# Delta attention: two 128 by 256 matmuls, whose results nobody reads, in front of the inverse's fourth product in the even units

## The diff under test

A new function issues two matmuls, each with 128 stationary columns and 256 moving columns, into `ps_out`; it waits for `oT_ready` of the unit whose `oT` it reads. No instruction reads the result: `gated` has read `ps_out` before `oT_ready` rises, and the next write to the bank is the gate product of the following step. It is called in even steps, between `level_product(C, 3)` and `product_t(D, 4)`.

```diff
+                def keep_clock(E):
+                    pe.wait_ge(sems["oT_ready"], E.n)
+                    for m in range(2):
+                        nc.tensor.matmul(ps_out[:, m * D:(m + 1) * D], oT[0][:, m * P:(m + 1) * P], wo[:, m, :], start=True, stop=True)
+
                 def tensor_step(A, B, C, D, E):
...
                     if C:
                         level_product(C, 3)
+                    if E and E.i == 0:
+                        keep_clock(E)
                     if D:
                         product_t(D, 4)
```

## The program it belongs to

```python
q, k, v = (silu(causal_conv4(x @ W.T)) for W in (Wq, Wk, Wv))      # per head
v_hat = k @ Wsv.T                                                  # a guess of v from k
s     = [l2(v_hat - v), l1(v_hat - v), 1 - cos(v_hat, v)]          # 3 features a token
beta, amp = sigmoid(mlp_b(s)), mlp_a(s)
g     = -exp(A_log) * softplus(k / |k| * amp + dt_bias)            # decay per channel
def step(S, t):                                                    # over 64 tokens
    S = S * exp(g_t)[..., None]
    delta = (v_t - k_t @ S) * beta_t
    S = S + outer(k_t, delta)
    return S, (q_t * scale) @ S
o = rmsnorm(o) * norm_w * sigmoid(x @ Wg1.T @ Wg2.T + bg2)
x = x + o.reshape(B, T, 2048) @ Wo.T
```

## Where the time went without the edit

| what | value |
|---|---|
| median of 3 runs | 7185.52 us (7180.57 to 7192.82) |
| span of the profiled execution | 7185.7 us |
| PE busy | 5916.0 us (82% of the span) |
| DVE busy | 5184.8 us (72%) |
| ACT busy | 3805.8 us (53%) |
| POOL busy | 2830.0 us (39%) |
| the delta attention's regular steps | 2203.48 to 6127.78 us |
| granted clock there | 0.92 |

### One profiled run, no edit

The page is one execution under the profiler, slowest core; times in us unless marked ns, Lnnn a source line. Parts: engine busy times, 40 slices in busy tenths (PEclk is TensorE's granted clock), DMA queues, the critical chain, the costliest instruction groups (busy, mean ns, idle before and its releaser), DMA issues. The chain is left out here.

```text
span 7185.7 us, 200500 instructions
## 1 busy us (share of the span) xinstructions
PE 5916.0 (82%) x69344; PEld 4205.5 (59%) x69345; DVE 5184.8 (72%) x11270; ACT 3805.8 (53%) x7867; POOL 2830.0 (39%) x4799
## 2 busy tenths in 40 slices
PE   6878999779177888988889888988898888688484
PEld 5767888545045656666666666665666666477342
DVE  6967777542357888888888888888888888555564
ACT  2334444212055676766666666666676666477121
POOL 2310000120335555555555555555555555300403
PEclk9979999889588999999999999999999999899597
DMA  1000000112200000000000000000000000000213
GB/s 33 0 17 6 5 5 4 49 53 86 68 15 11 15 14 14 15 13 15 13 15 13 15 13 15 13 15 15 13 15 13 15 13 13 9 12 31 98 62 100
DMA packets 136087, 172.77 MB, mean 24 GB/s; under 512 B 29104, under 2 KB 110096, under 8 KB 135184
## 3 DMA queue, kind: packets, MB, share of 16 engines
q1 hardware_dynamic: 122896, 135.34, 6.2%
q0 software_dynamic: 13056, 35.67, 1.6%
HBM read 128.74 MB, written 42.21 MB: 24 GB/s over the span
## 5 line engine op out<-in xcount | busy, mean ns | idle before, releaser
L2504 DVE TENSOR_TENSOR d_kq<-d_qkv,d_pre 128x512 f32<-128x512 f32 x768 | 527.3, 687 | 150.1 <-issue 146.4
L2469 DVE SCALAR_TENSOR_TENSOR d_y<-d_ps_kv,d_head,d_y 128x504 f32<-128x504 f32 (+2 forms) x768 | 562.0, 732 | 59.2 <-ACT d_y L2684 40.9
L2843 PE MATMUL d_ps_kv<-d_xnT,d_wqkv 128*128 (+1 forms) x1024 | 552.4, 666 | 32.8 <-issue 15.6
L2921 PE MATMUL d_ps_tx<-d_W,d_NT 64*64 64x64 f32 x10240 | 466.4, 234 | 102.1 <-DVE d_W L2552 100.0
L2921 PEld LDWEIGHTS d_ps_tx<-d_W,d_NT 64*64 64x64 f32 x10240 | 378.7, 143 | 263.0 <-issue 256.4
L1587 POOL MEMSET m_earlier<- 128x64 f32 x2 | 0.3, 151 | 1282.1 <-POOLq L3076 1282.1
L2908 PE MATMUL d_ps_level<-d_kq,d_ks 128*64 128x64 f32 x10240 | 494.3, 247 | 1.2 <-ACT d_vT L2648 0.7
L2347 POOL TENSOR_TENSOR d_roots<-d_radicand,d_power 128x20 f32<-128x20 f32 x128 | 459.6, 3591 | 10.0
L2676 ACT COPY d_T<-d_ps_tx 128x128 f32<-128x128 f32 x640 | 171.9, 269 | 515.2 <-PE d_ps_tx L2921 506.3
L2908 PEld LDWEIGHTS d_ps_level<-d_kq,d_ks 128*64 128x64 f32 x10240 | 399.5, 154 | 63.7 <-issue 15.4
L2933 PE MATMUL d_ps_tx<-d_T,d_W 64*64 64x64 f32 x8192 | 373.7, 234 | 59.6 <-ACT d_T L2676 59.6
(11 more groups left out here) (467 smaller groups left out, 16608.7 us busy)
## 6 DMA issues: line engine op xcount, KB each, us to landing
d_wqkv<-in_d_wqkv SPq DMA_DIRECT2D x128, 384.0 KB, 3.1
m_xg<-m_rows_in SPq DMA_DIRECT2D x144, 128.0 KB, 2.0
m_rows_out<-m_ye SPq DMA_DIRECT2D x144, 128.0 KB, 1.7
b_ctx<-in_ctx SPq DMA_DIRECT2D x64, 128.0 KB, 2.0
d_wg<-in_d_wg SPq DMA_DIRECT2D x128, 64.0 KB, 2.6
x_sb<-in_x SPq DMA_DIRECT2D x8, 512.0 KB, 7.5
m_wgu<-in_m_wgu SPq DMA_DIRECT2D x2, 2048.0 KB
out<-x_sb SPq DMA_DIRECT2D x8, 512.0 KB, 3.5
```

The costliest lines, as they stand in the source:

```text
L2469: ins = nc.vector.scalar_tensor_tensor(out3, in3, head[A.i][:, tap:tap + 1], out3, ALU.mult, ALU.add)
L2504: nc.vector.tensor_tensor(dst, src, by, ALU.mult).then_inc(sems["kq_ready"], 1)
L2843: last = nc.tensor.matmul(ps_qkv[j], wqkv[u.i][:, j, kt, :], xnT[:, kt, tokens(u)], start=(kt == 0), stop=(kt == KT - 1))
L2921: last = nc.tensor.matmul(ps_t[rows, j * S:(j + 1) * S], NT[rows, l - 1, j, :], lower_first(W[i][rows, 0, j, :], 2 ** l), start=True, stop ...
```

## A guess before measuring

The prediction took PE's clock fall in every even step, on the chain that sets the step, as the bound: 7185.7 less 61 x 2.66 = 162, plus 8 for three falls left, gives 7032 us; range 7015 to 7115.

## Measured

Faster: a run takes 1.9% less time than it did.

The changed kernel takes 7051.09 us (median of 4 runs, 7044.25 to 7070.32) beside 7189.17 us of the kernel before on the same chip; the ratio is 0.9814 with an interval of 0.9802 to 0.9827. The forecast was 7032, range 7015 to 7115. The profiled execution takes 7050.9 us, 134.8 less than before.

A forecast was written before the change was run, and what follows sets the result against it.

The forecast's parts named there:

- The fall is on the path that sets the step, and costs 2.66 us: Even steps of the delta attention: PE's clock halves on the step-setting chain; without it each pair gains 2.66 us.
- 1.74 from the odd step's pace: From `turn_features` to the next `pre`: even step 19.02 us, odd 17.28; lower bound of the gain, 1.74 us a pair.
- 0.92 for the out-projection that the even step lacks: Odd step's extra work behind `turn_features`: residual add 0.52 us, out-projection wait 0.40; the even step should save both.
- The two matmuls are hidden: Ahead of `product_t`: about 1.0 us of matmuls fits PE's 1.21 us wait for DVE; cost 0, at most 61 us.
- Falls that stay: Allowance in the sum for a changed pair length: one fall in twenty stays, 3 x 2.66 = 8 us.
- some falls stay: Rival: filling too short in some pairs, or falls come behind `turn_features`; 7105 us with half falling; chance 0.16.
- The cause of the fall: PE's idle time ahead of `turn_features`: 2.25 us in even steps brings the fall, 0.70 in odd does not.
- The sum's remark: With pairs of 62.2 instead of 64.85 us, PE's idle places may meet the clock gate differently from pair to pair.
- No fall moved to a regular odd step: Rival: falls move from even steps to odd ones, 4.0 us each; 82 us slower, 7268 us; chance 0.06.
- The fall stays: Rival: something in the even step that the filling does not touch causes the fall; 7185 us; chance 0.08.
- The Trainium skill's rule on long idle gaps: Only long gaps between matmul bursts matter; filling a gap of 1.21 us would bring nothing, 7185.7 us.
- A second HAM failure mode: psum-queue depth-cycling: Skill section on a kernel whose frequent small idles make the clock swing; the prediction said the trace agrees.

The follow-up runs named there:

- eleven steps of 61 in one kernel: The changed kernel with its two matmuls moved to the even step's end, behind the last `product_x`; 7196.55 us, ratio 1.0009 to the kernel before.
- the one with the wait alone: The changed kernel with the wait for `oT_ready` kept and both matmuls removed; 7186.07 us, ratio 1.0000 to the kernel before.
- the kernel with the longer step: The kernel before, without filling, plus two small logarithms on ACT ahead of L2725; 7191.51 us, ratio 1.0006.

## Review

### Why the prediction was right, and where it was off

*The fall is on the path that sets the step, and costs 2.66 us.* Right. Even steps without a fall take 30.58 us where 30.53 follows from 33.19 - 2.66, in the changed kernel and in five others, with one filling matmul and with five. From `turn_features` to the next `pre` the step shown takes 30.57 - 14.18 = 16.39 us; 16.36 was forecast. The two terms, 1.74 from the odd step's pace and 0.92 for the out-projection that the even step lacks, were taken from the odd step of the kernel before alone.

*The two matmuls are hidden.* Right; they take 1.13 us in each pair instead of 1.0, and in the even step five of them are still hidden.

*Falls that stay.* This term was mis-sized twice, in opposite directions. I left 3 falls of 61 without a row that says three, and there were 24; I priced each at 2.66 us, and they cost 31.96 - 30.58 = 1.4, since they begin 2 us later, when part of the chain through PE is over, and last 6.8 us instead of 10.2. So 3 x 2.66 = 8 us became 24 x 1.4 = 33 us. That the time came so near was in part luck: 24 falls at the price I had put would have made 7185.7 - 162 + 64 = 7088. By the sum with 33 us it would be 7057; the 6 us to the measured 7051 are less than the 9.5 us by which the profiled execution is shorter outside the regular steps. The rival "some falls stay" came in part, and where it had said, one place later, behind `turn_features`. Its reason, the 1.04 us for POOL left open, is borne out by the kernel with a third matmul there: 0 falls.

*The cause of the fall.* The prediction argued from two places, one with 2.25 us idle that always fell and one with 0.70 that never did. Filling the idle time does remove the falls, in five kernels and at two places, and in two of these kernels all of them. But the argument was too neat: with unchanged waits, eleven steps of 61 in one kernel and nine in another did not fall, and in the changed kernel two of every five even steps fall with the same filling. The sum's remark that with another pair length the idle places may meet the clock otherwise from pair to pair was the better guide. What is shown is that with this idle time filled (0.41 us of it left, or none) no regular step falls. That in the kernel before the pair's own length brought the fall to the same point each time is argued, not shown. Which of the two made the change from 61 to 24 falls (26 with only one matmul) is not separated, and whether narrower matmuls would fill the waits as well no run tests.

*The rivals.* No fall moved to a regular odd step in any kernel: among the 60 of each of the nine traces there is none. "The fall stays" is out by the result. The Trainium skill's rule on long idle gaps ("TensorE: Matmul & The Clock Gate", section "Why this matters for your kernels") would have left the time alone; here falls came with gaps of 1.2 and 1.0 us and went when these were filled, so the measurement decides against it. The Trainium skill's section "A second HAM failure mode: psum-queue depth-cycling" on the same page, on small idles, fits.

### What to carry to other kernels

Look at the granted clock step by step, not at its mean: 0.92 over a phase was one fall in every second step, at one place, on the path. Where PE waits for other engines just ahead of a fall, matmuls whose result nobody reads can fill the wait at no cost to that step, and the waits tell how many fit: here 1.21 and 1.04 us held five matmuls of 2.42 us together. In this kernel it paid to fill both waits of that stretch, not the larger only; two matmuls in one gap left 24 falls, a third in the next gap none (7023 us, 28 less).

### What was not expected of the hardware

- A fall can keep to one point of the program: in the kernel before and in the one with the wait alone it begins within some hundredths of a us of the same point in nearly every pair; 0.17 us more work made it wander over 2.2 us.
- The price of a fall depends on where it begins and how long it lasts: 1.4 us for 6.8 us of low clock from 15.8 to 16.4 us behind `pre` on, 2.6 for 10.2 us from 13.8 on, 3.7 for 13.7 us from 12.5 on (34.44 less 30.73 in the kernel with the longer step), and 1.1 to 1.35 for 3.4 us from 12.4 to 12.9 on.
- One matmul of 128x256 takes 0.70 us, two take 1.13 and five 2.42: 0.43 us for each beyond the first.
- Two matmuls in front of the key projection, where PE does not wait, cost nothing in a step without a fall; with the clock low, ACT waited 1.97 us behind them. Whether a busy PE is on the path hung on its clock.
